# Value matmuls of differential attention turned round: exponentials stationary, V with a ones column moving

**Profile.** The page is one execution under the profiler, slowest core; times in us unless marked ns, Lnnn a source line. Parts: engine busy times, 40 slices in busy tenths (PEclk is TensorE's granted clock), DMA queues, the critical chain, the costliest instruction groups (busy, mean ns, idle before and its releaser), DMA issues.

```text
span 2508.8 us, 36215 instructions; the slowest of 8 cores (2495.1 to 2508.8 us)
## 1 busy us (share of the span) xinstructions
PE 1919.0 (76%) x10952; PEld 623.7 (25%) x10952; DVE 1539.7 (61%) x2597; ACT 1354.5 (54%) x1455; POOL 554.0 (22%) x546
## 2 busy tenths in 40 slices
PE   2457885776677665799979889997888997488958
PEld 1123331111111121223323223332222333133423
DVE  3334783465643359965685646666664667877883
ACT  3243565777677654577766677776556772000100
POOL 3223561222321212221132201113211111300021
PEclk8778995555555585899979989997998999699979
DMA  9759883566555755542244522343533222262203
GB/s 194 161 84 234 250 259 118 180 186 192 174 169 170 208 157 146 163 125 69 63 111 136 130 61 80 82 113 69 123 102 96 74 77 81 42 164 76 72 1 109
DMA packets 178397, 319.90 MB, mean 128 GB/s; under 512 B 51932, under 2 KB 89052, under 8 KB 169760
## 3 DMA queue, kind: packets, MB, share of 16 engines
q0 software_dynamic: 55344, 190.86, 27.8%
q1 hardware_dynamic: 122864, 126.73, 19.1%
HBM read 301.77 MB, written 43.01 MB: 137 GB/s over the span
## 4 chain that ended last, share of the span: by engine, by line
PE 40%; issue 19%; DVE 15%; DMA 11%; ACT 11%; POOL 2%; DVEq 1%; SPq 1%; ACTq 0%; POOLq 0%
ACT eB L1022 9%; PE pm L860 7%; PE pb L822 6%; PE pv L860 5%; PE pv L837 4%; PE pm L874 4%; DMA wmb<-wmod 3%; PE pv L874 3%; PE pz L840 3%; DVE qtmp L1440 2%; PE pv L750 2%; DMA qd<-qo 2%; DMA rb<-yscr 1%; DMA kd<-qo 1%; PE pm L898 1%
## 5 line engine op out<-in xcount | busy, mean ns | idle before, releaser
L1020 ACT ACTIVATE eA<-pb,mneg 128x1024 bf16<-128x1024 f32 x512 | 570.5, 1114 | 464.9 <-PE pb L823 464.8
L1022 ACT ACTIVATE eB<-pb,mneg 128x1024 bf16<-128x1024 f32 x512 | 567.1, 1108 | 0.0
L837 PE MATMUL pv<-eA,vv 128*64 128x512 bf16 x1024 | 403.9, 485 | 64.1 <-DVE Bw L1218 59.2
L822 PE MATMUL pb<-qq,kk 32*128 32x512 bf16 x512 | 235.3, 460 | 223.1 <-ACT eB L1022 211.8
L838 PE MATMUL pv<-eB,vv 128*64 128x512 bf16 x1024 | 404.8, 485 | 0.0
L860 PE MATMUL pm<-xqt,wob 128*128 128x512 bf16 x1040 | 266.1, 387 | 15.4 <-DVE gs L1384 7.2
L860 PE MATMUL pv<-xqt,wob 128*128 128x512 bf16 x1008 | 254.5, 383 | 14.7 <-DVE prod L1395 8.1
L1038 ACT ACTIVATE th<-gs 128x512 f32<-128x512 f32 x128 | 80.7, 630 | 310.0 <-DVE gs L1384 310.0
L840 PE MATMUL pz<-eA,c_o 128*32 128x512 bf16 x1024 | 246.1, 474 | 0.0
L840 PE MATMUL pz<-eB,c_o 128*32 128x512 bf16 x1024 | 245.8, 473 | 0.0
L823 PE MATMUL pb<-qq,kk 32*128 32x512 bf16 x512 | 241.0, 471 | 0.0
(11 more groups left out here) (226 smaller groups left out, 3245.8 us busy)
## 6 DMA issues: line engine op xcount, KB each, us to landing
wfp<-wd POOLq DMA_DIRECT2D x32, 1024.0 KB, 6.9
xt<-x SPq DMA_DIRECT2D x8, 2048.0 KB, 16.0
xt<-wg POOLq DMA_DIRECT2D x16, 1024.0 KB, 11.1
xt<-wu POOLq DMA_DIRECT2D x16, 1024.0 KB, 8.2
kk<-kd SPq DMA_DIRECT2D x128, 128.0 KB, 3.2
wfp<-wg POOLq DMA_DIRECT2D x16, 1024.0 KB, 7.8
vv<-vd SPq DMA_DIRECT2D x64, 256.0 KB, 4.0
rAB<-rscr SPq DMA_DIRECT2D x64, 256.0 KB, 4.5
```

The costliest lines, as they stand in the source:

```text
L822: t.matmul(pb0[:, 0:512], k[0:32, ks], q[0:32, :], start=True, stop=True, tile_position=(0, 0))
L837: t.matmul(pv0[0:64, :], va, a[:, hs], start=first, stop=last, tile_position=(0, 0))
L1020: s_.activation(eA[s % 2][:], pb0[:], AF.Exp, scale=float(SCAL), bias=mneg[:, 2 * p:2 * p + 1]).then_inc(sm("exp_a"), 1)
L1022: s_.activation(eB[s % 2][:], pb1[:], AF.Exp, scale=float(SCAL), bias=mneg[:, 2 * p + 1:2 * p + 2]).then_inc(sm("exp_b"), 1)
```

**Starting point.**

- time, median of 3 runs: 2506.92 us (2503.58 to 2521.87)
- profiled execution: 2509.86 us, span of its slowest core 2508.8 us
- spans of the 8 cores: 2495.1 to 2508.8 us
- granted TensorE clock, mean: 0.812 to 0.814 of full speed
- TensorE matmul busy: 1919.0 us (76%)
- TensorE weight load busy: 623.7 us (25%); one of 128x128 for a filler matmul 99 ns
- VectorE busy: 1539.7 us (61%)
- ScalarE busy: 1354.5 us (54%)
- GpSimd busy: 554.0 us (22%)
- the two exponentials: 570.5 + 567.1 us of ScalarE
- the value matmuls: 404.8 + 403.9 us of TensorE, overlapping each other
- the matmuls of the sums: 246.1 + 245.8 us, overlapping each other

**Reference program.**

```python
h = layernorm(x) * (1 + ca) + sa
q = rope(h @ Wq) * hd ** -0.5; k = rope(h @ Wk); v = h @ Wv      # 32 maps of 32, 16 heads of 64
probs = softmax(q @ k.T)                                         # (32, 2048, 2048)
w = probs[:, 0] - lam * probs[:, 1]                              # per head: difference of its two maps
attn = w @ v                                                     # (16, 2048, 64)
attn = attn * rsqrt(mean(attn * attn, -1) + 1e-5) * subln_g * (1 - LAMBDA_INIT)
x = x + ga * (attn @ Wo)
h = layernorm(x) * (1 + cb) + sb
x = x + gb * bitlinear(silu(bitlinear(h, w_gate)) * bitlinear(h, w_up), w_down)
# bitlinear: ternary weights, activations rounded to 8 bits per token
```

**Patch.** The exponentials become the stationary operand, 128 queries at a time, and V with a 65th column of ones is the moving one, so that the sums come out beside the values. A step has 16 value matmuls of 65 moving columns, each with a weight load of 128x128, in place of 4 + 4 of 512 columns. The result has queries on partitions. VectorE takes the reciprocals and multiplies by them out of PSUM, once per head; GpSimd adds the two maps (the second carries -lambda) and squares; VectorE sums over each head, takes the rms factor and writes bf16; TensorE turns the result back with four identity matmuls per two heads (`AT`), and VectorE copies it to `attnq`. The copies of `pz` on ScalarE and all of the small round trips through DRAM are gone. `AT` is due 4 steps after two heads end, where the mean square was due after 13; the output projection is due 7 steps after the end of a query tile (before: 26), and its loads are moved forward. V is stored and loaded as 65 columns.

```diff
-    dr["vd"] = nc.dram_tensor("vd", [NPAIR * 128, NKC * 64], BF16)
-    for n in ("zscr", "rscr", "mscr", "yscr"):
-        dr[n] = nc.dram_tensor(n, [2, 4096], F32)
+    dr["vd"] = nc.dram_tensor("vd", [NPAIR * 128, NKC * VW], BF16)
     dr["vscr"] = nc.dram_tensor("vscr", [1, QT], F32)
...
+VW = 65
+
 NSTEP = NQT * NPAIR * 8
 GU_RATE = 1.75
+AT_AFTER = 4
+O_AFTER = 7
 
...
     fill, done = {}, {}
-    ms, ws = [("MS", dd) for dd in range(NQT * NDUO)], [("WS", 1)]
...
         after = lambda k, n: done[k] + n if k in done else None
-        if kind == "MS":
-            return duo_end(f) + 13
+        if kind == "AT":
+            return duo_end(f) + AT_AFTER
         if kind == "WS":
             return 156
         if kind == "O":
             if key[2] or not f:
-                return 128 * (f + 1) + 26 + key[2]
+                return 128 * (f + 1) + O_AFTER + key[2]
 
             rounded = after(("SC", f - 1), 13)
-            return rounded and max(128 * (f + 1) + 26, rounded)
+            return rounded and max(128 * (f + 1) + O_AFTER, rounded)
         if kind == "M":
             return after(("O", f, 7), 2)
...
     pb1 = base.enter_context(nc.psum_tensor("pb1", [128, 1024], F32))
-    pz = base.enter_context(nc.psum_tensor("pz", [128, 512], F32))
-    pv0 = base.enter_context(nc.psum_tensor("pv0", [128, 512], F32))
+    pvz = base.enter_context(nc.psum_tensor("pvz", [128, 1024], F32))
     pv1 = base.enter_context(nc.psum_tensor("pv1", [128, 512], F32))
     pm = base.enter_context(nc.psum_tensor("pm", [128, 512], F32))
+
+    pz, pv0 = pvz[:, 0:512], pvz[:, 512:1024]
...
             y.wait_ge(sm("v_copied"), 8 * (g + 1))
-            y.dma_start(bass.AP(dr["vd"], 256 * g, [[1024, 128], [128 * 1024, 16], [1, 256]]),
+            if g == 0:
+                y.wait_ge(sm("ones_set"), 3)
+            y.dma_start(bass.AP(dr["vd"], 4 * VW * g, [[NKC * VW, 128], [128 * NKC * VW, 16], [1, 4 * VW]]),
                         v4[g % 2][:].rearrange("p (n c) -> p n c", n=16)).then_inc(sm(f"v_stored{g % 2}"), 16)
...
             y.dma_start(vv[i][:], ap("vd")[128 * p:128 * (p + 1), :]).then_inc(done_, 16)
 
-        def hop(s):
-
-            n = (s - 9) // 8
-            if s >= 9 and s == pair_end(n) + 1 and n < 64:
-                y.wait_ge(sm("z_copied"), n + 1)
-                y.dma_start(bass.AP(dr["zscr"], 4096 * (n // 2 % 2) + 512 * (n % 2), [[1024, 4], [1, 512]]),
...
             if s % 8 == 1 and s // 8 + 1 < 64:
                 load_qkv(s // 8 + 1)
-            hop(s)
             for f in range(NQT):
                 tile_moves(f, s)
...
-        g.memset(c_o32[:], 1.0)
         g.memset(c_avg[:], 1.0 / D).then_inc(sm("ones_set"), 1)
+        for i in range(2):
+            g.memset(v4[i][:].rearrange("p (m c) -> p m c", c=VW)[:, :, VW - 1:VW], 1.0).then_inc(sm("ones_set"), 1)
 
...
             if m % 2 and 3 <= m < 59:
                 load_sum((m + 5) // 2)
 
-        def normalize(dd):
-            i, n = dd % 2, 4 * dd
-            step = sm("norm_pool")
-            g.wait_ge(sm("ratio_in"), 32 * (dd + 1))
-            g.wait_ge(sm("pv_copied"), 2 * dd + 2)
-            g.tensor_tensor(Aw[i][:], Aw[i][:], rAB[:, 0:QT], ALU.mult).then_inc(step, 1)
-            g.tensor_tensor(Bw[i][:], Bw[i][:], rAB[:, QT:2 * QT], ALU.mult).then_inc(sm("ratio_used"), 1)
-            g.wait_ge(step, 2 * dd + 1)
-            g.wait_ge(sm("ratio_used"), dd + 1)
-            g.tensor_tensor(Aw[i][:], Aw[i][:], Bw[i][:], ALU.subtract).then_inc(step, 1)
-            g.wait_ge(step, 2 * dd + 2)
-            if dd:
-                g.wait_ge(sm("ms_mm"), dd)
-            g.tensor_tensor(sqn[:], Aw[i][:], Aw[i][:], ALU.mult).then_inc(sm("sqn_set"), 1)
+        def difference(n):
+            i = n % 2
+            g.wait_ge(sm("pv_read"), n + 1)
+            if n >= 2:
+                g.wait_ge(sm("attb_set"), n - 1)
+            g.tensor_tensor(dif[i][:], nrm[i][:, 0:256], nrm[i][:, 256:512], ALU.add).then_inc(sm("dif_set"), 1)
+            g.wait_ge(sm("dif_set"), n + 1)
+            g.tensor_tensor(sqd[i][:], dif[i][:], dif[i][:], ALU.mult).then_inc(sm("sqd_set"), 1)
 
         def scale_odd(f, ic):
             u = NIC * f + ic
@@ -699,13 +648,12 @@
         load_w(1)
         for s in range(end_step + 1):
             for f in range(NQT):
-                if s == max(128 * (f + 1) + 10, done[("U", f - 1, NIC - 1)] + 1 if f else 0):
+                if s == max(128 * (f + 1) - 12, done[("U", f - 1, NIC - 1)] + 1 if f else 0):
                     if f:
                         g.wait_ge(sm("u_mm"), NIC * f)
                     load_square(wob[:], "wo", "wo_in")
-            dd = (s - 10 - 16) // 16
-            if s == duo_end(dd) + 10 and 0 <= dd < 32:
-                normalize(dd)
+            if s >= 8 and s % 8 == 0 and s // 8 <= 64:
+                difference(s // 8 - 1)
             for f in range(NQT):
                 for ic in range(1, NIC, 2):
                     if s == quant_at(f, ic):
...
             t.wait_ge(sm("exp_b"), s + 1)
             if j == 0 and n:
-                t.wait_ge(sm("pv_copied"), n)
-                t.wait_ge(sm("z_copied"), n)
-            a, b, v = eA[s % 2], eB[s % 2], vv[n % 2]
-            for h in range(2):
-                va, hs = v[:, 64 * (8 * h + j):64 * (8 * h + j + 1)], slice(512 * h, 512 * (h + 1))
-                first, last = j == 0 and h == 0, j == 7 and h == 1
-                t.matmul(pv0[0:64, :], va, a[:, hs], start=first, stop=last, tile_position=(0, 0))
-                t.matmul(pv0[64:128, :], va, b[:, hs], start=first, stop=last, tile_position=(0, 64), skip_group_check=True)
-            for r, src in ((0, a[:, 0:512]), (1, b[:, 0:512]), (2, a[:, 512:1024]), (3, b[:, 512:1024])):
-                ins = t.matmul(pz[32 * r:32 * (r + 1), :], c_o32[:], src, start=(j == 0), stop=(j == 7),
-                               tile_position=(0, 32 * r), skip_group_check=(r > 0))
-            ins.then_inc(sm("pvz_mm"), 1)
+                t.wait_ge(sm("pv_read"), n)
+            v = vv[n % 2]
+            for bank, e in ((0, eA[s % 2]), (512, eB[s % 2])):
+                for h in range(2):
+                    va = v[:, VW * (8 * h + j):VW * (8 * h + j + 1)]
+                    for c in range(4):
+                        o = bank + VW * c
+                        ins = t.matmul(pvz[:, o:o + VW], e[:, 512 * h + 128 * c:512 * h + 128 * (c + 1)], va,
+                                       start=(j == 0 and h == 0 and c == 0), stop=(j == 7 and h == 1 and c == 3),
+                                       skip_group_check=True)
+            ins.then_inc(sm("pv_mm"), 1)
 
         def turn(src, b):
             for j in range(4):
@@ -881,10 +828,12 @@
                 gate_up(key)
             elif kind == "D":
                 down(key)
-            elif kind == "MS":
+            elif kind == "AT":
                 b = take(key)
-                t.wait_ge(sm("sqn_set"), f + 1)
-                t.matmul(b[:, :], c_blk[:], sqn[:], start=True, stop=True).then_inc(sm("ms_mm"), 1)
+                t.wait_ge(sm("attb_set"), 2 * f + 2)
+                for c in range(4):
+                    ins = t.matmul(b[:, 128 * c:128 * (c + 1)], attb[f % 2][:, 128 * c:128 * (c + 1)], c_idb[:], start=True, stop=True)
+                ins.then_inc(sm("at_mm"), 1)
             elif kind == "WS":
                 b = take(key)
...
                 exps(s)
-            if s and s % 8 == 0 and s <= NSTEP:
-
-                n = s // 8 - 1
-                s_.wait_ge(sm("pvz_mm"), s)
-                if n >= 2:
-                    s_.wait_ge(sm(f"z_stored{n % 2}"), 16 * (n // 2))
-                s_.copy(zs[n % 2][:], pz[:, :]).then_inc(sm("z_copied"), 1)
             for key in fill.get(s - 1, []):
...
             v.tensor_mul(gacol[:, 8 * half:8 * half + 8], tabs[:], tsgn[:]).then_inc(ga, 1)
         v.wait_ge(ga, 13)
         v.wait_ge(sm("lamcol_set"), 1)
+        dv0 = sm("nlam_set")
+        v.tensor_scalar_mul(nlam[:], lamcol[:], -1.0).then_inc(dv0, 1)
+        v.wait_ge(dv0, 1)
         v.wait_ge(sm("gp_set"), 1)
 
 
-        def evacuate(n):
-            dd, i, pl = n // 2, (n // 2) % 2, n % 2
-            v.wait_ge(sm("pvz_mm"), 8 * (n + 1))
-            if dd >= 2:
-                v.wait_ge(sm("attn_set"), dd - 1)
-            rows = slice(64 * pl, 64 * (pl + 1))
-            v.tensor_copy(Aw[i][rows, :], pv0[0:64, :])
-            v.tensor_copy(Bw[i][rows, :], pv0[64:128, :]).then_inc(sm("pv_copied"), 1)
-
-        rc = Chain(sm("rec_step"))
-
-        def reciprocals(dd):
-            z = zt[dd % 2]
-            v.wait_ge(sm(f"zt_in{dd % 2}"), 16 * (dd // 2 + 1))
-            rc.up(v.tensor_tensor(zsum[:], z[:, 0:16], z[:, 16:32], ALU.add))
-            v.wait_ge(rc.sem, rc.n)
-            if dd:
-                v.wait_ge(sm("rec_stored"), 16 * dd)
-            rc.up(v.reciprocal(rec[:], zsum[:]))
-            v.wait_ge(rc.sem, rc.n)
```

(99 more changed lines are left out.)

35 lines of the change are left out of this document (removed).

**After the run.** New time over old: 0.9737, so faster.

The changed kernel takes 2443.48 us (median; 2439.88 to 2446.8), the kernel before 2508.67 us in the same comparison: ratio 0.9737, 95% interval 0.9721 to 0.9753. That is 65 us faster, inside the forecast range, with a gain a little over half of the 115 us that was forecast. Some executions of most kernels came out up to 4% longer, with the cores of one die at a lower granted clock; all ratios leave these out, and so does the time of the kernel with the late output projection.

The account below looks back on a forecast made before the run. The prediction took TensorE to bound steps with fillers and the ScalarE loop those without. Filled steps 60 us, ends of heads 25 and tail 30 gave 115: 2507 - 115 = 2392 us, 8 in 10 between 2315 and 2475.

Parts of the forecast that it names:

- The price of a pair of weight load and short matmul: Value matmuls on TensorE: 40 ns a pair, 0.64 us for 16 pairs, in place of 0.88 us of streaming.
- the strongest way to the other side: TensorE weight loads of 99 ns not hidden: values 2.02 us a step, about 2850 us; slower at all had chance 0.09.
- The floor of the step: Attention steps with fillers: fall from TensorE's 3.04 us to the 2.81 us of the ScalarE loop.
- 60 us from 360 filled steps: Attention steps with fillers: some 360 at about 0.17 us each, with what VectorE's order keeps back, give 60 us.
- VectorE's waits: VectorE's work per head hardly changes; its new waits for GpSimd are the main cost against the gain, no size given.
- The ends of heads: In attention, the 0.59 us copy of sums leaves ScalarE: 64 ends at about 0.4 us give 25 us.
- The tail: After attention: fillers start 19 steps earlier, two pieces of about 0.9 us each, taking about 30 us off.

**Why the prediction was right in direction and too large in size.**

**What made the kernel faster.** Three things. First, TensorE's work on values and sums in one step, up to the scores, fell from 0.88 to 0.58 us, in steps that TensorE bounded: with fillers the median step went from 3.04 to 2.81 us. With every value matmul issued twice the group took 1.07 us, attention (first to last exponential) went from 1628 back to 1676 us, against 1670 before the change, and the time from 2443 to 2489 us. Second, the ends of heads got shorter, as ScalarE's copy of the sums and the round trips through DRAM are gone; this is read from the traces, and no run took it alone. Third, the output projection starts 19 steps earlier, which took work from behind the last exponential into attention: with it due as before the stretch behind attention was 421.0 us in place of 387.4, attention 15 us shorter, and the time 2450 us, 7 us more.

**The price of a pair of weight load and short matmul.** The prediction took 40 ns, 0.64 us for 16, with 27 ns if loads hide and 54 if not. It was 30 ns at full clock: loads of 128x128 hide almost entirely even under matmuls of 65 columns. So the strongest way to the other side, loads of 99 ns laid open, did not happen. The "Trainium skill", page "TensorE: Matmul & The Clock Gate", section "Back-to-back issue gap", gives N/2.4 + 2.5 ns as the gap of an isolated matmul at 2.4 GHz, 29.6 ns by that for 65 columns as an estimate, and the trace agrees with its 30. The same section says that this counts too little at small N, and names about 81 ns for sustained pairs with N of 128; 16 pairs at that price would be an estimated 1.3 us. Sixteen pairs with 65 columns took 0.49 us here, so the measurement decides.

**The floor of the step.** The prediction said that a filled step, one with two pieces of other TensorE work, falls to the 2.81 us of ScalarE's loop, two exponentials and the way back through new scores. That was right: the median is 2.81.

**The step that failed: 60 us from 360 filled steps.** This term was 360 steps at 0.17 us. There were 286 steps with two filler pieces in attention (267 before), and their median fell by 0.23 us, but their mean only from 3.35 to 3.31 us (core 5), about 11 us. All of attention fell by 42 us, where 60 from these and 25 from the ends of heads were forecast. What kept it back most is the rms factor of two heads. The change places it on VectorE ahead of the product and gate of the fillers: a chain of small operations, each waiting for the last, 4.6 us in one case followed through the trace. ScalarE's tanh waits for the gate and the next exponentials stand behind it; that wait grew from 13.5 to 55.0 us on core 5. Two heads take 16 steps, and the steps 2 and 3 behind their end went from 3.09 and 3.30 us to 4.32 and 4.31, 0.4 us of the first from a once-per-tile piece that moved there. With two of the three Newton rounds left out the time fell to 2398 us, 45 less, attention by 35, and the mean filled step to 3.17 us (core 5), 0.18 less than before the change. With the chain moved behind the fillers' work of the same step attention was 18 us shorter (time 2419 us), while the step behind got longer, 3.87 us for 3.20.

**VectorE's waits.** The prediction held that VectorE's work per head hardly changes, and named waits for GpSimd as the main cost. Its busy time did change little, 1540 to 1493 us. The waits for GpSimd are real, 25.7 us in 24 waits on core 5 behind the first query tile, none over 1.8 us, and what they cost was not tested. The prediction left out what the runs show as the larger cost: where VectorE's own chain stands in its queue, and whom it keeps waiting.

**The ends of heads: 25 us were forecast.** Here the prediction was too low. In steps 0, 1, 8 and 9 of each 16, past the first 128 steps, core 5 gained 2.69 us, 24 times, about 65 us. The copy of the sums on ScalarE and its wait (33.1 us) are gone, and these steps hold the shorter value group too. The group is the smaller share: with every value matmul issued twice, a group even longer than the old one, these steps still took about 42 us less than before. The shift of the once-per-tile pieces makes up about 9 of the 65 us. In the first 128 steps, without fillers, only 2.5 us were gained (390.4 to 387.9 us on core 5).

**The tail: 30 us were forecast.** It became 45 us shorter. The schedule accounts for 34 us, as the run with the projection at its old steps shows. The other 11 stand early in this stretch: on core 5 the same piece (the transposes of `run`) starts 72.0 us behind the last exponential before the change and 62.0 us in that run. Before the change TensorE waits there 4.32 us for GpSimd's squares and 6.7 us in all for VectorE's gate, where it waits 4.4 us for the gate in that run; no run took these apart. Of the 34 us, 15 are paid back in attention, a cost that the prediction left out.

**What the prediction did not have at all: the store of V.** With a column of ones V is stored in pieces of 520 bytes in place of 512. A packet of those takes 74 to 93 ns, not 30 to 34, the store of V lands after 26.2 us and not 10.8 (medians, core 5), and GpSimd, which needs the buffers of Q again, waited 37.0 us for the stores of Q in place of 13.2. The longest of these waits, in the timeline of core 5:

```profile
246.86 2.52 POOL L576 TENSOR_TENSOR qo<-t1r,t2r 128x512 bf16<-128x512 f32 x2 [30.83 <-DMA qd<-qo]
```

Attention started 14 us later, 9 to 14 over all kernels with these pieces. With the pieces padded to 576 bytes it started at 400.8 us as before the change, and the time was 2424 us.

**The sum.** Ahead of attention +14, attention -42, behind it -45 is 73 us as a sum of medians; the median span fell by 71 us, the slowest by 66. With the rms chain cut to one round and the store padded, the kernel took 2386 us, near the 2392 forecast. That nearness is partly luck: the forecast had none of these two costs, but its terms for the ends of heads and the tail were low, and its count of filled steps was high.

**The clock.** In the stall followed in the trace the clock made the loss larger. TensorE had been idle for 2.34 us, the granted clock stood at 0.50, the 1.2 GHz level, and eight fillers took 3.39 us in place of 1.74. How much of the 35 us of the rms chain is the clock's was not separated.

**What to carry to other kernels.**

When an engine works in order, ask of each new chain on it not how busy it makes the engine but who stands behind it in the queue: 4.6 us of tiny dependent operations on VectorE held up a gate, a tanh and then the exponentials that set the pace. A weight load of 128x128 with as few as 65 moving columns cost 30 ns a pair here, so turning a matmul round can pay when its result has few columns. And when a layout gains a column, look at the byte length of the pieces that the DMA writes: pieces 8 bytes longer made attention start 9 to 14 us later here, and padding them to 576 bytes gave it back.

**What the hardware showed that was not expected.**

- Stores to DRAM in pieces of 520 bytes took 74 to 93 ns a packet (means by core), pieces of 512 bytes 30 to 34 and of 576 bytes 33 to 40. Whether the length or the start address of the 520 byte pieces does it was not separated; the padding changed both.
- More work on TensorE made the steps without fillers shorter. With the value matmuls issued twice, the first 128 steps took 382.4 us on core 5 and not 387.9, and the granted clock was higher. The windows of 450 to 800 us, changed kernel first and then with the matmuls twice, have a granted clock of 0.50 and 0.67:

```profile
450.00:800.00 350.00, 188.43 (x2339) 122.80 (x2336) 171.08 (x248) 245.36 (x232) 78.13 (x96) 0.50 0.57 176
```

```profile
450.00:800.00 350.00, 249.12 (x4239) 191.79 (x4236) 174.99 (x258) 248.44 (x235) 79.90 (x98) 0.67 0.60 178
```

- At the lower clock the pace of the pairs falls too: eight of them were 0.43 us apart from the next eight, 54 ns a pair, against 30 at full clock (core 5, around 701 us).
